# Attention passes of a graph network: where the next spread is made, and when TensorE loads its columns

### Which function is being tuned?

```python
edge_index = jnp.stack([src, dst])
...
for _ in range(STEPS):                       # STEPS = 2
    edge_feat = jnp.concatenate([h[src], h[dst]], axis=-1)
    messages = _mlp2(edge_feat, msg_W1, msg_b1, msg_W2, msg_b2)
    att = jax.nn.sigmoid(_mlp2(edge_feat, att_W1, att_b1, att_W2, att_b2))
    weighted = messages * att
    aggregated = jax.ops.segment_sum(weighted, dst, num_segments=num_nodes)
    combined = jnp.concatenate([h, aggregated], axis=-1)
    new_h = _mlp2(combined, upd_W1, upd_b1, upd_W2, upd_b2)
    h = new_h + h + global_repr
```

### What does the change do?

VectorE makes the spread of the next quad after the first pair's sum and dots of this quad, and no longer at its start. TensorE keeps four sets of eight registers and loads each quad's set once, in the middle of the quad three before it; before, each quad's set was loaded twice, at the start of the quad that expands it and of the quad that adds it up. The wait for `mark` stands behind the first expansion of a quad.

```diff
--- before.py
+++ after.py
@@ -65,6 +65,7 @@
     def __init__(self, nc, ctx):
         self.nc, self.ctx = nc, ctx
         self.sems, self.used = {}, {}
+        self.where_regs = []
 
     def sb(self, name, shape, dt=F32, ctx=None):
         self.used[name] = self.used.get(name, 0) + 1
@@ -1447,15 +1448,18 @@
 class Where:
 
 
-    def __init__(self, k, eng, table):
-        self.k, self.eng, self.table = k, eng, table
-        self.regs = [eng.alloc_register(f"where_{k.uid()}") for _ in range(2 * QUAD)]
+    def __init__(self, k, eng, table, quads=1):
+        self.eng, self.table = eng, table
+        while len(k.where_regs) < quads:
+            k.where_regs.append([eng.alloc_register(f"where_{k.uid()}") for _ in range(2 * QUAD)])
+        self.sets = k.where_regs[:quads]
 
     def load(self, quad):
 
-        self.eng.load(self.regs, self.table[0:1, bass.ds(quad, 1), :].rearrange("p g j -> p (g j)"))
-        col = [self.eng.snap(r, min_val=0, max_val=(NW - 1) * P) for r in self.regs[:QUAD]]
-        scalar = [self.eng.snap(r, min_val=COL, max_val=COL + 2 * NW - 2) for r in self.regs[QUAD:]]
+        regs = self.sets[quad % len(self.sets)]
+        self.eng.load(regs, self.table[0:1, bass.ds(quad, 1), :].rearrange("p g j -> p (g j)"))
+        col = [self.eng.snap(r, min_val=0, max_val=(NW - 1) * P) for r in regs[:QUAD]]
+        scalar = [self.eng.snap(r, min_val=COL, max_val=COL + 2 * NW - 2) for r in regs[QUAD:]]
         return col, scalar
 
 
@@ -1887,10 +1891,6 @@
                 for q in range(NQ):
                     g = i * NQ + q
                     at = i * in_body + q * QUAD
-                    if q + 1 < NQ:
-                        spread_quad(i, q + 1, g + 1)
-                    elif not last:
-                        spread_quad(i + 1, 0, g + 1)
                     eng.wait_ge(s_done, g + 1)
                     eng.scalar_tensor_tensor(mark[:, q, :, :], k.tile_no[:, 0:P].unsqueeze(1).to_broadcast([P, QUAD, P]), 0.0,
                                              words[:, bass.ds(at, QUAD), D_LOC].unsqueeze(2).to_broadcast([P, QUAD, P]),
@@ -1909,6 +1909,12 @@
                             t = q * QUAD + j
                             eng.scalar_tensor_tensor(ring[:, t, D:W2], ring[:, t, D:W2], 0.0, w_att[:, :], ALU.max, ALU.mult,
                                                      accum_out=dot[:, t:t + 1]).then_inc(s_dot, 1)
+                        if pair:
+                            continue
+                        if q + 1 < NQ:
+                            spread_quad(i, q + 1, g + 1)
+                        elif not last:
+                            spread_quad(i + 1, 0, g + 1)
             eng.memset(att[:, :, 1], 1.0).then_inc(s_set, 1)
             eng.sem_inc(s_add, 1)
             spread_quad(0, 0, 0)
@@ -1937,7 +1943,8 @@
 
         @block.tensor
         def _(eng):
-            tiles = Where(k, eng, k.where)
+            tiles = Where(k, eng, k.where, LAG + 2)
+            found = {}
 
             def expand(g, q, pair, cols):
 
@@ -1952,15 +1959,17 @@
                 for q in range(NQ):
                     g = i * NQ + q
                     more = q + LAG < NQ or not last
-                    if more:
-                        ahead, _ = tiles.load(g + LAG)
-                    now, scalar = tiles.load(g)
+                    now, scalar = found[g]
                     if more:
                         eng.wait_ge(s_spread, g + (LAG + 1))
-                    eng.wait_ge(s_mark, g + 1)
                     for j in range(QUAD):
                         if more and j % 2 == 0:
-                            expand(g + LAG, (q + LAG) % NQ, j // 2, ahead)
+                            expand(g + LAG, (q + LAG) % NQ, j // 2, found[g + LAG][0])
+                        if j == 0:
+                            eng.wait_ge(s_mark, g + 1)
+                        if j == 2 and g + LAG + 1 < NT // QUAD:
+
+                            found[g + LAG + 1] = tiles.load(g + LAG + 1)
                         eng.wait_ge(s_msg, g * QUAD + (j + 1))
                         eng.matmul(k.psf[:, bass.ds(now[j], D)], mark[:, q, j, :], ring[:, q * QUAD + j, 0:D],
                                    start=False, stop=False, skip_group_check=True)
@@ -1975,11 +1984,12 @@
             eng.wait_ge(s_set, 1)
             if loads:
                 eng.wait_ge(s_here, 16)
+            for g in range(LAG + 1):
+                found[g] = tiles.load(g)
             for g in range(LAG):
-                first, _ = tiles.load(g)
                 eng.wait_ge(s_spread, g + 1)
                 for pair in range(2):
-                    expand(g, g, pair, first)
+                    expand(g, g, pair, found[g][0])
             for i in range(bodies):
                 body(i, i == bodies - 1)
     k.end_phase()
```

### What does the profiler show before the change?

How to read it: one execution, slowest core, us unless ns; L and a number is a source line. 1 busy time by engine, 2 the same in 40 slices (tenths; PEclk the granted TensorE clock), 3 DMA queues, 4 the chain that set the end, 5 groups by cost and what they waited for, 6 DMA issues and landing times. The chain is left out here.

```text
span 7156.0 us, 93007 instructions
## 1 busy us (share of the span) xinstructions
PE 5165.1 (72%) x29088; PEld 3538.1 (49%) x29088; DVE 3080.1 (43%) x7293; ACT 1678.8 (23%) x4273; POOL 2467.0 (34%) x2524
## 2 busy tenths in 40 slices
PE   3546767777777677777789899999999986333333
PEld 1335556777765666666644444444444433323323
DVE  5878986666664555555566222112111122111101
ACT  2008983433442222222201101001010021000000
POOL 0852005555553666666400000000000003666666
PEclk7659999989998888888899999999999987555555
DMA  3439995444442333333374553553545514111112
GB/s 121 155 104 344 327 306 161 128 122 125 128 123 86 103 103 103 103 103 103 72 285 174 196 193 135 193 193 135 195 158 170 193 60 162 46 46 47 46 46 52
DMA packets 460316, 1009.73 MB, mean 141 GB/s; under 512 B 66081, under 2 KB 309718, under 8 KB 449494
## 3 DMA queue, kind: packets, MB, share of 16 engines
q1 hardware_dynamic: 348454, 711.13, 29.7%
q0 software_dynamic: 111536, 293.76, 14.7%
HBM read 768.42 MB, written 236.21 MB: 140 GB/s over the span
## 5 line engine op out<-in xcount | busy, mean ns | idle before, releaser
L1873 POOL DMA_INDIRECT ring<-rows,stage x1428 | 1395.3, 977 | 1523.9 <-issue 961.7
L1728 POOL DMA_INDIRECT ring<-rows,stage x808 | 776.8, 961 | 2841.6 <-ACT stage L1712 2469.1
L1375 PE MATMUL ps<-strip,trans_part 128*128 128x512 f16 (+1 forms) x8232 | 1606.4, 356 | 23.2 <-DVE trans_part L1292 23.2
L1947 PE MATMUL ps<-here,spread 128*128 x3264 | 1055.7, 452 | 622.8 <-DVE ring L1905 445.6
L1375 PEld LDWEIGHTS ps<-strip,trans_part 128*128 128x128 bf16 x8232 | 756.5, 98 | 928.0 <-issue 77.2
L1947 PEld LDWEIGHTS ps<-here,spread 128*128 128x128 f32 x3264 | 631.8, 215 | 746.5 <-issue 684.4
L1905 DVE TENSOR_TENSOR ring<-ring,ps 128x512 f32<-128x512 f32 x816 | 560.0, 686 | 954.2 <-remote 419.3
L1779 PE MATMUL ps<-ring,mark 128*128 128x128 f32 x1616 | 398.3, 404 | 714.3 <-issue 354.9
L1965 PE MATMUL ps<-ring,mark 128*128 128x128 f32 x3264 | 752.0, 320 | 0.0
L1779 PEld LDWEIGHTS ps<-ring,mark 128*128 128x128 f32 x1616 | 341.6, 300 | 771.0 <-issue 770.7
L1965 PEld LDWEIGHTS ps<-ring,mark 128*128 128x128 f32 x3264 | 626.5, 214 | 58.8
(11 more groups left out here) (339 smaller groups left out, 5365.6 us busy)
## 6 DMA issues: line engine op xcount, KB each, us to landing
strip<-adj SPq DMA_DIRECT2D x392, 800.0 KB, 4.3
adj<-piece SPq DMA_DIRECT2D x120, 640.0 KB
locs<-loc_rows SPq DMA_DIRECT2D x420, 128.0 KB
ahead<-ahead_piece SPq DMA_DIRECT2D x125, 320.0 KB
back<-back_piece SPq DMA_DIRECT2D x125, 320.0 KB
sheet<-ahead SPq DMA_DIRECT2D x25, 1600.0 KB
sheet<-back SPq DMA_DIRECT2D x25, 1600.0 KB
ring<-rows,stage POOLq DMA_INDIRECT x2236
```

What stands on the lines that cost most here:

```text
L1375: last = eng.matmul(k.ps[:, b, 0:cols], part[:, (step * NW + w) % TABLES, m, t * D:(t + 1) * D], strip[:, at % RING, c0:c0 + cols], start= ...
L1728: eng.indirect_dma_start(ring[:, t, :], None, rows, bass.IndirectOffsetOnAxis(stage[:, t:t + 1], 0)).then_inc(s_full[q], 16)
L1873: eng.indirect_dma_start(ring[:, t, :], None, rows, bass.IndirectOffsetOnAxis(stage[:, t:t + 1], 0)).then_inc(s_full[q], 16)
L1947: last = eng.matmul(hid[:, j, :], spread[:, q, t * P:(t + 1) * P], here[:, bass.ds(cols[t] * 2, W2)], start=True, stop=True)
```

### What were the times without the change?

| | before |
|---|---|
| median of 3 | 7170.69 us (7156.6 to 7184.87) |
| profiled execution | 7157.71 us, span 7156.0 us |
| attention passes | from 1085 to 3535 us of the span |
| TensorE busy, whole span | 5165.1 us (72%) |
| VectorE busy | 3080.1 us (43%) |
| GpSimd busy | 2467.0 us (34%) |
| VectorE's sums waiting for "remote", 2300 to 3535 us | 303.3 us, 77 times |
| the same, 1085 to 2150 us (most of pass one) | 92.0 us, 35 times |
| one gather on GpSimd | 0.95 us, then 0.30 us to the next |

### What happened to the run time?

New time over old: 1.0043, so close to no change.

| | before | after |
|---|---|---|
| median of 10 runs | 7171.59 us (7156.6 to 7192.21) | 7203.84 us (7196.01 to 7211.48) |
| ratio after / before | | 1.0043, 95% interval 1.0031 to 1.0056 |
| profiled execution, span | 7156.0 us | 7190.2 us |
| pass one, first sum to last | 1058.5 us | 1086.1 us |
| pass two, first sum to last | 1305.1 us | 1307.5 us |

The change was to save 75 us and costs 32 us, nearly all of it in pass one. Words used from here on: an expansion is the four recorded matmuls that fill `hid` for one pair of tiles, a sum is VectorE's operation that reads them, and half clock is TensorE at a granted clock of 0.5, 1.2 GHz of 2.4. Here is the changed kernel's busy time in the two stretches of the earlier trace rows; the columns are PE, PEld, DVE, ACT, POOL, then granted clock, DMA share and GB/s.

The account below looks back on a forecast made before the run. A VectorE-TensorE loop through one PSUM tile pair was taken to set pass one's quads, gathers and data waits to limit pass two; 65 us plus 10 us gained gave 7171 - 75 = 7096 us, 8 in 10 between 7045 and 7155.

Parts of the forecast that it names:

- the three outcomes: Whole program: faster by over 0.5% at 0.75, within 0.5% at 0.2, slower at 0.05.
- The loop and its hand-overs: Pass one, VectorE and TensorE: loop of 4.5 us a quad falls to about 4.0, 0.4 us counted of 0.5.
- the load that is left: TensorE, behind the second expansion: one register load adds to its 3.9 us of work, so 0.4 of 0.5 us counted.
- What disturbs the loop stays as it was: Pass one: about 0.7 us of 5.2 a quad, late gathers and body ends, stay; less a fifth, 65 us gained.
- 303 us of waits in pass two "for data to land": Pass two, 6.4 us a quad with four gathers: most of the gain there becomes a longer wait for data.
- a small number for pass two: Pass two: 10 us gained, the rest lost to longer waits.
- The other side, 7220 us: Attention passes: later spread delays index rows, mid-quad load holds TensorE 0.3 us in 408 quads; about 7220 us, no own chance.

### Why was the prediction wrong, and what was right in it?

The prediction was 7096 us, 8 in 10 between 7045 and 7155, from a loop 0.4 us a quad shorter; measured were 7203.84 us against 7171.59, 0.43% slower: outside the range, and of the three outcomes "within 0.5%", to which it had given 0.2.

**Main cause.** In the attention passes TensorE's "expansion done" (`s_exp`, which lets VectorE's sum read the pair of tiles in `hid`) reaches VectorE over 1 us late, up to 6 us, in about one expansion of five, and it does so beside GpSimd's gathers. The change shortened the loop as planned, and in pass one that gain (48 us, from a sum to the next expansion) was outweighed by more of such lateness (from an expansion's recorded end to its sum: 182 us in place of 132; single delays over 1 us: 97 us before, 149 after) and by what goes with it, TensorE at half clock (1.2 GHz) for 240 us in place of 136, which lengthened the expansions by 25 us. Pass one went from 1058.5 to 1086.1 us. With the gathers left out the same change takes pass one from 931.0 to 840.2 us, and the whole program is 176 us faster by it (6683.4 to 6507.7 us); with as many bytes brought by SyncE in the gathers' place, in plain loads of contiguous rows, the changed kernel's passes take 841 and 840 us.

**The loop and its hand-overs: right.** The prediction took 0.5 us a quad for the two register loads in front of the expansion, and 4.0 us for the loop with 0.1 lost to the load that is left. The gap from a quad's last sum to the next quad's expansion went from 0.67 to 0.25 us, also with the loads moved alone, and the quad without gathers takes 4.10 us in place of 4.53. Counted at 0.4 us a quad, the gain is 0.44 there (90.8 / 204).

**"What disturbs the loop stays as it was": the step that failed.** The sum took 5.2 us a quad as 4.5 of loop and 0.7 of late gathers and body ends that a faster loop leaves alone, and so kept four fifths of the 0.4 us. The 0.7 were neither, and they didn't stay. With the gathers gone, quads run at the loop's own pace through all body ends, and the rows of a quad land 10.8 us (median, pass one before) before their sum. The 0.7 us are late completions of TensorE and the low clock: pass one of the kernel before takes 127.5 us more with the gathers than without (1058.5 against 931.0, the two not measured side by side): 116 more between an expansion and its sum and 32 more in slower expansions, less 20 in the time from a sum to the next expansion. With the change the same two parts grew by 50 and 25 us.

**303 us of waits in pass two "for data to land": misread.** (They stand in the table before the change, not in the rows that the prediction names.) The profile says "remote", a release that it can't tie to an instruction, and the text ahead of the prediction took it for the landing of rows. With SyncE's loads in place of the gathers, no sum waits for "remote". From that reading came a small number for pass two, 10 us gained, near the 2.4 us that were lost: that was luck. The data's landing sets no pace there (without the gathers pass two goes from 943.8 to 853.4 us by the change); what takes the time is TensorE's counts coming late, 293 us in single delays over 1 us before and 320 after.

**The other side, 7220 us: near in size, wrong in kind.** It had a later spread hold back the index rows and the mid-quad load hold TensorE. The spread moved alone makes no difference clear of the noise (ratio 1.0012, 0.9996 to 1.0028), nor do the loads moved alone (0.9988, 0.9969 to 1.0008), and without gathers the whole change gains 176 us with both in place.

**Why the two halves together cost what neither costs alone** is shown only in part. Over these traces of pass one, the length goes with the delays over 2 us, not with all delays:

| pass one of | delays over 1 us | over 2 us | half clock | length |
|---|---|---|---|---|
| register loads moved alone (B) | 128, 164 us | 14, 37 us | 65 us | 1055.0 us |
| before (A) | 49, 97 us | 15, 46 us | 136 us | 1058.5 us |
| spread moved alone (B) | 64, 120 us | 19, 57 us | 148 us | 1070.0 us |
| changed (A) | 59, 149 us | 38, 119 us | 240 us | 1086.1 us |
| changed, again (C) | 63, 173 us | 43, 144 us | 254 us | 1108.1 us |
| changed, no gathers (B) | 0 | 0 | 14 us | 840.2 us |

This is one execution each, in three settings: the kernel before had a median of 7171.59 us in A, 7225.52 us in B and 7216.57 us in C (B and C are two chips, that of A is not on record), and its trace is from A alone. The profiled execution with the loads moved alone (7193 us) was 27 us under the median of its kernel. Pass two doesn't follow this order: 1305 us before and 1308 changed (both A), 1327 with the loads alone, 1329 with the spread alone, 1324 changed again, with 66, 70, 79, 59 and 74 delays over 2 us. So the table says what a slow pass one looks like, and not how the two halves work together.

In both kernels and passes, 179 of the 189 delays over 2 us had half-clock time within a few microseconds. A long delay so costs twice, as a wait and in the expansions after it: one that runs wholly at half clock takes 2.07 us (median) in place of 1.13. What makes the waits long when both halves are in place, I argue but have not shown: a late completion also holds back `s_done`, on which GpSimd's next quad waits, so GpSimd goes on with the gathers it has been allowed and then stops, and the release often comes about that stop: of the 38 delays over 2 us in pass one of the changed kernel, 18 ended in a pause of GpSimd and 13 in the last gather before one. In pass two of the changed kernel, with four gathers a quad in place of three, the longest common delay is 6.0 us (13 times), against 4.9 us at most in pass one, which fits. No run paced the gathers.

**What stays open** is the mechanism between the two engines. VectorE held back is ruled out: `s_exp` itself moves late, 0.02 us before the sum in each of the 303 delays over 1 us that have a record of it. Six semaphores that VectorE and ScalarE move in the same passes were never over 0.012 us behind, so it lies with TensorE's. There it may be the semaphore's update that is held, or the matmuls themselves, whose ends in the records are modelled. The Trainium skill, "Perfetto Trace Analysis", section "Tensor Engine Instruction (MATMUL, LD_WEIGHTS)", says the same: the end is an estimate, and the semaphore moves when PSUM has acknowledged the writes. So the records can't part the two. The Trainium skill, "SBUF — State Buffer", section "SBUF: two separate sides", says that TensorE's ports to SBUF never wait on anyone, and describes a lock between VectorE and GpSimd. The lock doesn't explain these rows, in which VectorE waits for a late count of TensorE. If the matmuls were held at their reads, the measurement would differ from the page; if the update is held, the page says nothing of it. No run here tells which. Part of the total is unexplained as well: 4 of the 34 us between the two spans lie outside the two passes.

### What carries over to other kernels?

Before pricing a shorter loop, cut its pace into hand-overs and find out what the rest above the undisturbed quad is; if completions are late or the clock falls there, the rest isn't a constant and can take more than the loop gives. "remote" in a wait says only that no instruction is known to end it: compare the semaphore's time with the landing of the data before calling it a DMA. Where a tight loop between TensorE and another engine runs beside gathers issued by GpSimd, look first at when TensorE's semaphores move after its matmuls, and try to bring the rows in another way: here taking them off GpSimd was worth over 700 us (7241.96 to 6481.43 us on one chip), against 32 that the change moved (with plain loads of contiguous rows, though; no run fetched the rows the edges ask for in that way).

### What did the runs show of the hardware that was not expected?

- TensorE's completions reached VectorE up to 6 us late (at the start of pass two 6.7 and 9.3) while GpSimd's gathers ran (310 of 1382 over 1 us), none over 1 us with GpSimd at rest (0 of 246; in the kernel with the spread moved alone one, of 1.01 us), and not with more bytes moving through SyncE's queue (160 GB/s).
- Of the counts of TensorE, VectorE and ScalarE only TensorE's were late: its second one, `s_done`, by over 1 us in 233 of 740 records of the two kernels, and by 0.014 us in all 407 with SyncE's loads; six counts of VectorE and ScalarE beside the gathers by 0.012 us at most, in 6911 records.
- Delays over 1 us are rare after an expansion begun at half clock: in pass one 0 of 40 before and 0 of 71 after, against 108 of 703 begun at full clock; in pass two of both kernels together 15 of 239, against 187 of 575. Why is not known.
- The mean granted clock of the whole program follows the change: 0.831 to 0.833 in five runs of the changed kernel, 0.840 to 0.846 in eight of the kernel before on the same chip.
